# Cross-attention and mixture of experts: gate's exponential one slot later, four experts from fp32 to fp16 halves

**Trace summary.** The page is one execution under the profiler, slowest core; times in us unless marked ns, Lnnn a source line. Parts: engine busy times, 40 slices in busy tenths (PEclk is TensorE's granted clock), DMA queues, the critical chain, the costliest instruction groups (busy, mean ns, idle before and its releaser), DMA issues. The chain is left out here.

```text
span 128.2 us, 3324 instructions
## 1 busy us (share of the span) xinstructions
PE 119.8 (94%) x1191; PEld 89.7 (70%) x1191; DVE 104.4 (81%) x404; ACT 93.1 (73%) x191; POOL 59.1 (46%) x62
## 2 busy tenths in 40 slices
PE   6987899999999999999999999799999999999970
PEld 2674686678769668778678788587776687767770
DVE  0619999897999999987999999668999997587770
ACT  4248467996779918994899857894999287989900
POOL 7199354334165940349338520637347724433300
PEclk9999999999999999999999999999999999999999
DMA  2999920000000000200000003000000011000003
GB/s 87 314 285 300 293 62 8 0 0 0 5 0 0 0 8 0 82 5 0 0 0 5 0 0 90 0 0 0 3 5 3 0 36 51 3 0 5 0 0 87
DMA packets 9905, 5.56 MB, mean 43 GB/s; under 512 B 504, under 2 KB 9888, under 8 KB 9888
## 3 DMA queue, kind: packets, MB, share of 16 engines
q1 hardware_dynamic: 9744, 5.27, 15.1%
q10 hardware_dynamic: 144, 0.07, 0.2%
HBM read 4.28 MB, written 1.05 MB: 42 GB/s over the span
## 5 line engine op out<-in xcount | busy, mean ns | idle before, releaser
L728 POOL TENSOR_TENSOR h_lo<-h,h_hi 128x512 f16<-128x512 f32 x23 | 27.5, 1195 | 43.4 <-ACT h L603 26.2
L603 ACT ACTIVATE h<-psH,b1T 128x512 f32<-128x512 f32 x58 | 39.3, 686 | 0.2 <-PE psH L414 0.2
L602 ACT ACTIVATE h_hi<-psH,b1T 128x512 f16<-128x512 f32 x46 | 31.6, 687 | 10.0 <-PE psH L414 10.0
L915 DVE SCALAR_TENSOR_TENSOR acc<-psY,weight_y,acc 128x128 f32<-128x128 f32 x125 | 35.1, 343 | 1.6 <-PE psY L435 1.4
L410 PE MATMUL psH<-x_hi,w_hi 128*128 128x512 f16 x62 | 23.5, 379 | 1.1 <-DVE h L894 0.7
L435 PE MATMUL psY<-w_hi,h_hi 128*128 128x128 f16 x208 | 24.6, 219 | 0.0
L435 PE MATMUL psY<-w_lo,h_hi 128*128 128x128 f16 x208 | 24.6, 219 | 0.0
L414 PE MATMUL psH<-x_lo,w_hi 128*128 128x512 f16 x62 | 23.5, 379 | 0.0
L411 PE MATMUL psH<-x_hi,w_lo 128*128 128x512 f16 x62 | 23.5, 379 | 0.0
L899 DVE TENSOR_TENSOR h_lo<-h,h_hi 128x512 f16<-128x512 f32 x20 | 13.8, 688 | 7.1 <-ACT h L603 6.9
L435 PEld LDWEIGHTS psY<-w_hi,h_hi 128*128 128x128 f16 x208 | 16.6, 98 | 2.6
(11 more groups left out here) (191 smaller groups left out, 202.3 us busy)
## 6 DMA issues: line engine op xcount, KB each, us to landing
w_sb<-in_L_ffn_W_dram SPq DMA_DIRECT2D x8, 256.0 KB, 4.7
out_dram<-acc SPq DMA_DIRECT2D x3, 256.0 KB, 2.3
x_sb<-in_x_dram SPq DMA_DIRECT2D x2, 256.0 KB, 4.4
ctx_sb<-in_ctx_dram SPq DMA_DIRECT2D x2, 256.0 KB, 4.6
x_sb<-in_x_dram SPq DMA_DIRECT2D x1, 512.0 KB, 6.8
ctx_sb<-in_ctx_dram SPq DMA_DIRECT2D x1, 512.0 KB, 7.8
out_dram<-acc SPq DMA_DIRECT2D x2, 128.0 KB, 2.6
wq_sb<-in_L_xattn_Wq_dram ACTq DMA_DIRECT2D x1, 64.0 KB, 2.7
```

Source lines behind the costliest of these rows:

```text
L602: nc.scalar.activation(h_hi[:, C * (e % 2) + c, :], psH[c][:, :], ACT.Relu, bias=bias, scale=scale)
L603: nc.scalar.activation(h[:, C * (e % 2) + c, :], psH[c][:, :], ACT.Relu, bias=bias, scale=scale).then_inc(h_ready, 1)
L728: nc.gpsimd.tensor_tensor(h_lo[:, i, :], h[:, i, :], h_hi[:, i, :], ALU.subtract).then_inc(hlo0_ready, 1)
L915: last = nc.vector.scalar_tensor_tensor(out=o, in0=y, scalar=weight_y[:, g % 2, t, e:e + 1], in1=o, op0=ALU.mult, op1=ALU.add)
```

**Timings so far.**

- time, median of 2 runs: 129.53 us (128.53 to 130.54)
- profiled execution: time, span: 129.96 us, 128.2 us
- TensorE matmul busy: 119.8 us, 94%
- VectorE busy: 104.4 us, 81%
- ScalarE busy: 93.1 us, 73%
- GpSimd busy: 59.1 us, 46%
- granted TensorE clock: 1.00 throughout
- 26 to 52 us: TensorE, VectorE, ScalarE busy: 25.81, 24.56, 20.36 us
- 52 to 58 us: TensorE, VectorE, ScalarE busy: 5.89, 5.11, 5.78 us

**Reference program.**

```python
# x, ctx: (32, 64, 128); Wq: (128, 128); E = 8 experts, hidden 256
def xattn(ctx, x, Wq):                       # per sequence of 64
    q = x @ Wq; k = v = ctx @ Wq
    s = where(causal, q @ k.T / sqrt(128), -inf)
    return softmax(s) @ v

def ffn(x, gate_W, W1, b1, W2, b2):
    gates = softmax(x @ gate_W)
    g, i = top_k(gates, 2); g = g / (sum(g) + 1e-8)
    cw = sum(one_hot(i, 8) * g[..., None], axis=1)
    out = x
    for e in range(8):
        h = relu(x @ W1[e] + b1[e])
        out = out + cw[:, e:e + 1] * (h @ W2[e] + b2[e])
    return out

x = x + xattn(ctx, layernorm(x), Wq)
x = x + ffn(layernorm(x), gate_W, W1, b1, W2, b2)
```

**Modification.**

`FULL` keeps the first expert of group 0 and the last of group 3; experts (0,3), (1,0), (2,0) and (3,0) go over to fp16 halves. The list of experts whose c = 0 `h` VectorE writes is now one of its own, `RELU_ON_DVE`: (0,2), (0,3), (1,3), (2,3), (2,7), before (0,2), (1,2), (1,3), (2,1), (2,3), (2,7). `TWO_ON_POOL` keeps its part for GpSimd and is (0,2), (0,3), (1,0), (1,3), (2,0), (2,3), (2,7), (3,0). ScalarE makes the gate's exponential in slot 30, behind the relus of the next group's first expert, and not in slot 29, ahead of them.

```diff
-    FULL = ((0, 3), (0,), (0,), (0, 7))
-    TWO_ON_POOL = ((2,), (2, 3), (1, 3, 7), ())
+    FULL = ((0,), (), (), (7,))
+    TWO_ON_POOL = ((2, 3), (0, 3), (0, 3, 7), (0,))
+    RELU_ON_DVE = ((2, 3), (3,), (3, 7), ())
...
+    def relu_on_dve(g, e):
+        return e in RELU_ON_DVE[g]
+
     def relus(g, e):
-        return up_to(two_on_pool, g, e)
+        return up_to(relu_on_dve, g, e)
...
-        X_OUT, KEYS_OUT, VALUES_OUT, EXPS, PROBS_OUT, X_HI, GATE_EXP = 11, 13, 15, 16, 18, 26, 29
+        X_OUT, KEYS_OUT, VALUES_OUT, EXPS, PROBS_OUT, X_HI, GATE_EXP = 11, 13, 15, 16, 18, 26, 30
...
-                    if c == 0 and two_on_pool(g, e):
+                    if c == 0 and relu_on_dve(g, e):
                         nc.scalar.activation(h_hi[:, C * (e % 2), :], psH[0][:, :], ACT.Relu, bias=bias,
...
-                    if two_on_pool(g, e):
+                    if relu_on_dve(g, e):
                         pool.wait_ge(h0_ready, relus(g, e))
...
-                if two_on_pool(g, e):
+                if relu_on_dve(g, e):
                     dve.wait_ge(h_ready, (g * E + e) * C + 1)
...
-                elif is_split(g, e):
+                elif is_split(g, e) and not two_on_pool(g, e):
                     i = C * (e % 2) + 1
```

**Forecast.** TensorE, busy 94% of the span from the first expert on, was taken as the bound: 1.8 us and a 0.67 us wait saved, 2.5 us, less 0.9 us given back, net 1.6 us, so 127.9 us (126.6 to 129.4, 8 in 10).

**Effect.** Change in run time: +2.7%.

| | before | after |
|---|---|---|
| time, median | 130.26 us (10 runs, 127.98 to 130.9) | 132.54 us (11 runs, 130.8 to 133.5) |
| ratio, 95% interval | | 1.0267 (1.0196 to 1.0337) |
| profiled execution: time, span | 129.96, 128.2 us | 132.99, 131.2 us |
| matmul busy | 119.8 us | 120.4 us |
| VectorE, ScalarE, GpSimd busy | 104.4, 93.1, 59.1 us | 110.4, 98.2, 66.0 us |

The account below looks back on a forecast made before the run.

Parts of the forecast that it names:

- TensorE's saving of 0.45 us per converted expert: Four experts go from fp32 (3.08 us a turn) to halves (2.63 us), so TensorE has 1.8 us less to do.
- the wait behind (2,1)'s relu: TensorE's 0.67 us wait for VectorE's copy of that relu goes, since ScalarE now makes it.
- The exponential and ScalarE's room: ScalarE's nine more relus, 5.1 us, mostly fit in the 5.9 us of three waits lost ahead of the gate's exponential.
- 0.3 us given back at each of three group starts because ScalarE is full there: Behind group starts ScalarE is busy 5.78 of 6.00 us (52 to 58 us) and TensorE arrives sooner: 0.9 us lost.
- GpSimd's new subtractions were free, as it was idle there: GpSimd takes both subtractions of a first expert, about 1.2 us each, in time where it was idle.
- VectorE's 94% as the way to the slower side: ScalarE and VectorE pace groups 0 to 2, relus and exponential delay: 4 us lost, 131.0 us; slower by over 2%: 0.08.

**Why the prediction was wrong.**

The kernel was expected to take 127.9 us (126.6 to 129.4), 1.6 us less than before. It takes 132.54 against 130.26 us, ratio 1.0267 (1.0196 to 1.0337), and is slower instead of faster.

**Main cause of the measured slowdown.** It is the conversion of expert (0,3), the fourth of group 0. With that expert alone converted the kernel took 131.7 us against 128.89 (ratio 1.0215); with all of the change but that expert it took 129.4 (1.0014, no difference that can be measured). In the trace it costs 3.65 us between the hidden products of (0,5) and (0,7), through GpSimd blocking VectorE and, in the profiled executions, the halved TensorE clock behind that wait, in three steps:

1. TensorE's turn with (0,3) is 0.34 us shorter, so ScalarE has `h` of (0,5) ready before GpSimd is free, where GpSimd used to wait 0.87 us for it, and GpSimd starts its subtraction 0.46 us sooner (36.41 against 36.87 us). VectorE meanwhile starts on the two subtractions of (0,4) 0.42 us later than before (36.19 against 35.77 us, and 0.7 us later if both are counted from the turns of the first experts, which began 0.28 us earlier after the change). Both the relu of (0,3) that it now makes and GpSimd's new subtractions of (0,3), which block it, can make it late: with the relu back on ScalarE it was blocked instead, and came late all the same.
2. GpSimd's subtraction of (0,5) therefore gets in between VectorE's two. It and VectorE's second one do not run side by side: GpSimd's ends at 36.41 + 1.48 = 37.89 us, and VectorE's, which should take 0.68 us, stands at 1.64 and ends 0.55 us after that. TensorE waits 2.08 us for it. With one wait added that holds GpSimd back until VectorE is done, the subtraction took 0.69 us again, TensorE's wait fell to 1.12 us, and the kernel took 130.04 us (1.0099). The Trainium skill ("SBUF — State Buffer", Who interferes with whom) states that a VectorE instruction with two inputs in SBUF, the on-chip memory, contends with a GpSimd instruction that reads SBUF, because its second input comes through the shared read interface. This trace agrees, with 1.64 against 0.68 us.
3. Behind the 2.08 us in which TensorE did nothing, its granted clock was 0.50 in 40 to 42 us, that is 1.2 GHz instead of 2.4. The hidden product's matmuls there start 0.43 us apart (39.74, 40.16, 40.59), otherwise 0.22. The stretch from (0,6) to (0,7) grew by 1.65 us. With GpSimd held back and the wait at 1.12 us it grew by 0.03, the clock at 1.00. The Trainium skill ("TensorE: Matmul & The Clock Gate", What's actually happening) states that the throttled clock is the default and that activity releases the throttle. The trace agrees with the two levels: 0.50 behind the wait, 1.00 again from 44 us on.

**TensorE's saving of 0.45 us per converted expert: right in the sum.** The turns of (1,0) and (3,0) are 0.44 and 0.45 us shorter, (0,3)'s 0.34. (2,0)'s is 1.27 us shorter, and 0.67 of that is the wait behind (2,1)'s relu, which is gone. Together that is 2.5 us, the size of the forecast.

**The exponential and ScalarE's room: right in the main.** ScalarE was to find room for nine more relus because the exponential no longer made it wait. Its three waits of 5.9 us are gone from the list, its busy time grew by the forecast 5.1 us (93.1 to 98.2), and the relus of (1,0) begin right behind TensorE (the first half of their product ends at 48.98 us, the first relu starts at 49.02). But TensorE's weight loads now wait 4.4 us for ScalarE's `h` between 30 and 126 us, in 14 places, and not 2.4 us in 7.

**0.3 us given back at each of three group starts because ScalarE is full there: right in kind, wrong in size.** One turn after each first expert, TensorE lost 0.18, 0.64 and 0.56 us again, and 0.14 and 0.13 more in the middle of groups 1 and 2. That is 1.65 us, not 0.9. Arriving earlier at work that waits for ScalarE's softmax and relus or, in group 3, for VectorE, which first finishes the gate's weights, TensorE only waits longer. The kernel with these three conversions and without (0,3) gained 0.56 us in the trace and nothing measurable in time.

**GpSimd's new subtractions were free, as it was idle there: wrong.** GpSimd had the time, but its subtractions blocked VectorE, which the forecast put at nothing. In the gate's work of groups 1 and 2 one VectorE instruction grew from 0.22 and 0.23 to 1.08 us each, and in group 3 two grew from 0.23 to 1.06 and from 0.20 to 0.87 us. With (0,3) alone converted, and so no new subtractions there, they took 0.23 and 0.20 us. In group 3 VectorE was then late with the subtraction of (3,1), and TensorE waited 0.33 us for it. No run holds GpSimd back there, so what this costs in time is not shown.

**The step that failed: group 0 was priced as if only TensorE's sum counted there.** The fp32 expert (0,3) was taken as one of four alike, worth 0.45 us. But its longer turn was the slack in a stretch where VectorE was busy 24.56 of 26 us, and where TensorE already waited 0.26 us for VectorE's subtraction before the change. The prediction named VectorE's 94% as the way to the slower side, at 131.0 us and a chance of 8%. The side was right and the mechanism was not: the extra relus did not each delay a hidden product, and the later exponential held nothing up in the trace. With the relu of (0,3) given back to ScalarE, GpSimd still got in, TensorE waited 1.86 us, and the kernel took 131.34 us against 130.32 (ratio 1.0189, 1.0044 to 1.0334).

**What stays open.** How much of the slowdown is the clock: in the trace it is 1.65 us, but single executions of the changed kernel with a mean clock of 0.987 and of 0.997 do not separate in time (130.8 to 133.5 and 131.98 to 132.47 us). With (0,3) alone converted, the one execution of four with a mean clock of 1.00 still took 131.1 us, the three at 0.987 took 131.65 to 131.91. What happens outside the expert loop is open too. The table has TensorE's way from the hidden product of (0,1) to that of (3,7), 98.90 us before, in one trace each, and beside it the medians of all runs:

| kernel | way in the trace, against before | median, against before beside it |
|---|---|---|
| the change | +2.59 us | +2.28 us |
| (0,3) alone converted | +3.12 us | +2.81 us |
| the change without (0,3) | -0.56 us | +0.51 us |
| the change, GpSimd held back behind VectorE | +0.17 us | +1.15 us |
| the change, a piece of weight preparation one slot later | +1.14 us | +2.86 us |
| the change, the relu of (0,3) back on ScalarE | +0.86 us | +1.02 us |

The third, fourth and fifth rows have 1.0 to 1.7 us in the medians that the loop does not show. So the loop bears out the main cause, and with GpSimd held back almost all of its loss is gone, but the times of these kernels have a part that no run here explains.

**What to carry to other kernels.**

Before a bounding engine's turn is shortened, look who is the last to arrive at its next wait: where a 0.26 us wait already stands in the row, time saved ahead of it can come back as waiting. Two engines that share a read path have an order in time that no semaphore fixes; if one of them feeds the bounding engine, check in the timeline which goes first, for a shift of 0.4 us can turn it round and add a whole instruction of the other. Where that happens, a wait on the engine off the critical path can be worth more than moving work: here it gave a ratio to before of 1.0099, moving a piece of weight preparation 1.0232. Leaving the expert in the crowded stretch alone gave 1.0014.

**What the runs showed that I had not expected.**

- A wait on GpSimd, added to a kernel that is limited elsewhere, brought it from a ratio of 1.0267 (1.0196 to 1.0337) to one of 1.0099 (1.0061 to 1.0136).
- The excluded pairs of instructions cost both ways: VectorE's 0.68 us became 1.64 behind GpSimd, and GpSimd's 1.16 us became 1.67 (31.81 us after the change) when VectorE's `w_lo` piece had started 0.04 us before.
- Idle stretches of TensorE of 1.12 us and, in one execution, of 1.86 us left the granted clock at 1.00; 2.08 us was followed by 0.50 in two different kernels. These are four traces, and no limit between them is shown.
- The frame around the expert loop varies by as much as the effects: the first product of (0,1) came between 20.36 and 21.31 us in the seven traces, and the span ended 2.2 to 4.1 us after VectorE's last instruction. A change of half a microsecond in the loop can't be judged from the single times.
